# First layer's low-rank up-projection: two rounded (fp32r) passes with high and low parts stacked in the partitions, and its sum written over its input

## What was changed

`up0` is loaded twice, one copy under the other (128 partitions), and rounded to fp32r by ScalarE (`up0h`); VectorE makes the rest, `up0l`, for the first 64 partitions. The gated columns `hw0` are written twice, side by side, so that their transposes fill 128 partitions with two copies. ScalarE rounds all 128 partitions into `hw0T` (fp32r), and VectorE then overwrites the lower 64 with what the rounding left off (`hw0T_low`). `delta0` makes two fp32r products for each one of before: `up0h` with the stacked high and low parts, and `up0l` with the high part. `x1T` is now the same memory as `xT`.

```diff
--- before.py
+++ after.py
@@ -54,14 +54,16 @@
 
 
         xT = sb("xT", [P, NB, K, T])
-        x1T = sb("x1T", [P, NB, K, T])
+        x1T = xT
         base0 = sb("base0", [P, K, D])
         probe0 = sb("probe0", [P, K, Q0])
         bias0 = sb("bias0", [P, K])
         lora = sb("lora", [P, NB, 2, K, R])
         loraB = sb("loraB", [P, K, NB, R])
         warm = sb("warm", [P, D])
-        up0 = sb("up0", [E0 * R, D])
+        up0f = sb("up0f", [2 * E0 * R, D])
+        up0h = sb("up0h", [2 * E0 * R, D], fp32r)
+        up0l = sb("up0l", [E0 * R, D], fp32r)
         slots = sb("slots", [1, 2 * NB], i32)
         C_ID, C_OWN, C_LOW0 = 0, P, P + 2
         C_LOW1 = C_LOW0 + E0 * E0
@@ -77,8 +79,8 @@
         left0 = sb("left0", [P, NP, K, P])
         right0 = sb("right0", [P, NP, Q0])
         q0T = sb("q0T", [P, NP, 2, T])
-        hw0 = sb("hw0", [T, NB, E0 * R])
-        hw0T = sb("hw0T", [E0 * R, NB, T])
+        hw0 = sb("hw0", [T, NB, 2, E0 * R])
+        hw0T = sb("hw0T", [2 * E0 * R, NB, T], fp32r)
 
         mix1f = sb("mix1f", [P, K, M1])
         mix1h = sb("mix1h", [P, K, M1], fp32r)
@@ -157,7 +159,10 @@
         route0_step = sem("route0_step")
         hw0_ready = sem("hw0_ready")
         hw0T_done = sem("hw0T_done")
-        hw0T_ready = sem("hw0T_ready")
+        hw0T_hi = sem("hw0T_hi")
+        hw0T_lo = sem("hw0T_lo")
+        up0_hi = sem("up0_hi")
+        up0_lo = sem("up0_lo")
         delta0_done = sem("delta0_done")
         x1T_ready = sem("x1T_ready")
         x1n_done = sem("x1n_done")
@@ -212,7 +217,8 @@
                     sp.wait_ge(slots_in, 16)
                     load_lora(sp, "sp")
                 sp.dma_start(xT[:, 2 * j:2 * j + 2], xT_dram[:, 2 * j:2 * j + 2]).then_inc(x_in[j], 16)
-            sp.dma_start(up0[:], up0_dram).then_inc(up0_in, 16)
+            for h in range(2):
+                sp.dma_start(up0f[h * E0 * R:(h + 1) * E0 * R], up0_dram).then_inc(up0_in, 16)
 
             def load_cond(b, p):
                 s = sp.value_load(slots[0:1, bass.ds(NB + b, 1)], min_val=0, max_val=cond1_dram.shape[0] - 1)
@@ -321,7 +327,7 @@
             def hw0T_copy(h):
                 act.wait_ge(hw0T_done, h + 1)
                 nc.scalar.copy(hw0T[:, h * HB:(h + 1) * HB],
-                               hw0T_ps[h][0:E0 * R, :].rearrange("p (b t) -> p b t", b=HB)).then_inc(hw0T_ready, 1)
+                               hw0T_ps[h][:].rearrange("p (b t) -> p b t", b=HB)).then_inc(hw0T_hi, 1)
 
             def x1n_copy(b):
                 act.wait_ge(x1n_done, b + 1)
@@ -334,6 +340,8 @@
                 nc.scalar.copy(y_sb[p][:], y_ps[:]).then_inc(y_ready, 1)
 
             act.wait_ge(consts_in, 16)
+            act.wait_ge(up0_in, 32)
+            nc.scalar.copy(up0h[:], up0f[:]).then_inc(up0_hi, 1)
             cond_hi(0, 0, 0)
             cond_hi(0, 0, 1)
             exp0(0)
@@ -451,6 +459,9 @@
                                                ALU.add, ALU.mult).then_inc(q0T_ready, 2)
 
 
+
+            dve.wait_ge(up0_hi, 1)
+            TT(up0l[:], up0f[0:E0 * R], up0h[0:E0 * R].bitcast(fp32), ALU.subtract).then_inc(up0_lo, 1)
 
             def route(r, logits, nb, e, low, chain, at, low_ready, ex_ready, b):
                 def after(n):
@@ -498,10 +509,18 @@
                                                r0[h]["inv"][:].to_broadcast([T, HB, E0]),
                                                ALU.mult, ALU.mult).then_inc(route0_step, 1)
                 dve.wait_ge(route0_step, chain + 11)
-                TT(hw0[:, h * HB:(h + 1) * HB].rearrange("p b (e r) -> p b e r", r=R),
-                   q0_ps[h][:, :, E0:Q0].rearrange("p b (e r) -> p b e r", r=R),
-                   r0[h]["gate"][:].rearrange("p b (e a) -> p b e a", a=1).to_broadcast([T, HB, E0, R]),
-                   ALU.mult).then_inc(hw0_ready, 1)
+                for c in range(2):
+                    TT(hw0[:, h * HB:(h + 1) * HB, c].rearrange("p b (e r) -> p b e r", r=R),
+                       q0_ps[h][:, :, E0:Q0].rearrange("p b (e r) -> p b e r", r=R),
+                       r0[h]["gate"][:].rearrange("p b (e a) -> p b e a", a=1).to_broadcast([T, HB, E0, R]),
+                       ALU.mult).then_inc(hw0_ready, 1)
+
+            def hw0T_low(h):
+                dve.wait_ge(hw0T_hi, h + 1)
+                half = slice(E0 * R, 2 * E0 * R)
+                at = hw0T[half, h * HB:(h + 1) * HB]
+                TT(at, hw0T_ps[h][half, :].rearrange("p (b t) -> p b t", b=HB), at.bitcast(fp32), ALU.subtract
+                   ).then_inc(hw0T_lo, 1)
 
             def cond_lo(b, p, half):
 
@@ -527,11 +546,13 @@
 
             route0(0)
             cond_lo(0, 0, 0)
+            hw0T_low(0)
             cond_lo(0, 0, 1)
             x1_pair(0)
             x_lo(0, 0)
             route0(1)
             x1_pair(1)
+            hw0T_low(1)
             x_lo(1, 1)
             cond_lo(1, 1, 0)
             x1_pair(2)
@@ -647,11 +668,12 @@
                 m.then_inc(q0_done, 1)
 
             def hw0_transpose(h):
-                pe.wait_ge(hw0_ready, h + 1)
+                pe.wait_ge(hw0_ready, 2 * (h + 1))
                 if h > 0:
-                    pe.wait_ge(hw0T_ready, h)
+                    pe.wait_ge(hw0T_lo, h)
                 for b in range(HB):
-                    m = nc.tensor.transpose(hw0T_ps[h][0:E0 * R, b * T:(b + 1) * T], hw0[:, h * HB + b], ident)
+                    m = nc.tensor.transpose(hw0T_ps[h][:, b * T:(b + 1) * T],
+                                            hw0[:, h * HB + b].rearrange("p c n -> p (c n)"), ident)
                 m.then_inc(hw0T_done, 1)
 
             def x1_transpose(b):
@@ -665,12 +687,14 @@
                 m.then_inc(x1n_done, 1)
 
             def delta0(j):
-                pe.wait_ge(hw0T_ready, j // 2 + 1)
+                pe.wait_ge(hw0T_lo, j // 2 + 1)
                 for k in range(K):
                     if 0 < j < NP - 1 and k % 2 == 0:
                         pe.wait_ge(x1T_ready, 2 * (j - 1) + k // 2 + 1)
-                    last = mm(delta0_ps[j][k // 2][:, k % 2 * 2 * T:(k % 2 + 1) * 2 * T], up0[:, k * P:(k + 1) * P],
-                              hw0T[:, 2 * j:2 * j + 2], start=True, stop=True)
+                    ps = delta0_ps[j][k // 2][:, k % 2 * 2 * T:(k % 2 + 1) * 2 * T]
+                    cols = slice(k * P, (k + 1) * P)
+                    mm(ps, up0h[:, cols], hw0T[:, 2 * j:2 * j + 2], start=True, stop=False)
+                    last = mm(ps, up0l[:, cols], hw0T[0:E0 * R, 2 * j:2 * j + 2], start=False, stop=True)
                     if k % 2:
                         last.then_inc(delta0_done, 1)
 
@@ -766,7 +790,7 @@
             right_factors(2)
             hw0_transpose(0)
             right_factors(3)
-            pe.wait_ge(up0_in, 16)
+            pe.wait_ge(up0_lo, 1)
             delta0(0)
             delta0(1)
             x1_transpose(0)
```

## The computation

```python
# layer 0
c   = x @ W + b + 2.0 * (x @ lora_A[slot]) @ lora_B[slot]
g   = softmax over the top 2 of c @ Wr.T (4 experts), else 0
mid = c @ A[e].T                               # rank 16, 4 experts: 64 columns
x1  = x + 4.0 * sum_e g[e] * (mid[e] @ B[e].T) # the up-projection: 64 -> 512
# layer 1
y   = x1 @ cond_weight[slot].T
out = x1 + y @ W_base.T + b_base + top-2-of-8 low-rank experts of y
```

## The kernel as it stood

| | before |
|---|---|
| median of 3 runs | 109.51 us (108.83 to 109.7) |
| span of the profiled execution | 107.0 us |
| PE busy | 97.3 us (91%) |
| DVE busy | 66.1 us (62%) |
| ACT busy | 45.9 us (43%) |
| POOL busy | 38.6 us (36%) |
| mean granted clock of TensorE | 0.978 of full speed |
| records of `delta0`'s matmul (L672) | 32, for 16 products in the program |
| landing of `up0` | 9.2 us after its issue at 8.4 us |
| first `cond1h` cast (ACT L298) | at 19.83 us, after 7.25 us of waiting for its load |

### Its profile

One profiled execution on the slowest core, in us unless ns is written; L12 is line 12 of the kernel. 1 busy time (PEld: TensorE's weight loads), 2 busy tenths in 40 slices (PEclk: granted clock), 3 DMA queues, 4 the chain that ended last, 5 costly groups with the idle time before them and its releaser, 6 DMA issues.

```text
span 107.0 us, 1810 instructions
## 1 busy us (share of the span) xinstructions
PE 97.3 (91%) x530; PEld 80.4 (75%) x530; DVE 66.1 (62%) x194; ACT 45.9 (43%) x78; POOL 38.6 (36%) x32
## 2 busy tenths in 40 slices
PE   4999499899998999499999999999999999999950
PEld 2424388787786878398798898798798798799930
DVE  1000341487697799929769578678677777456850
ACT  0041500559744972564734824815915914420000
POOL 2420000040910194254742842843743744910000
PEclk9999958999999999999999999999999999999997
DMA  1999999995360003800183075085094002020004
GB/s 27 247 334 279 360 356 378 411 407 205 119 279 3 0 0 49 346 0 0 28 325 144 0 276 215 0 282 215 3 309 178 0 0 98 3 98 0 0 25 171
DMA packets 5224, 16.50 MB, mean 154 GB/s; under 512 B 754, under 2 KB 1650, under 8 KB 4066
## 3 DMA queue, kind: packets, MB, share of 16 engines
q1 hardware_dynamic: 3250, 13.79, 35.9%
q10 hardware_dynamic: 1872, 2.44, 6.5%
q0 software_dynamic: 96, 0.20, 0.6%
HBM read 14.32 MB, written 2.10 MB: 154 GB/s over the span
## 4 chain that ended last, share of the span: by engine, by line
PE 69%; DVE 12%; DMA 6%; SPq 4%; ACT 3%; issue 3%; DVEq 0%
PE bank L720 8%; PE bank L638 8%; PE bank L721 8%; PE bank L722 8%; PE bank L687 7%; DMA lora<-lora_dram 6%; PE bank L689 6%; PE bank L688 6%; DVE cond1l L512 4%; PE bank L672 4%; PE bank L712 2%; DVE x1T L525 2%; PE bank L702 2%; PE bank L704 2%; PE bank L703 2%
## 5 line engine op out<-in xcount | busy, mean ns | idle before, releaser
L254 POOL TENSOR_TENSOR cond1l<-cond1f,cond1h 128x512 fp32r<-128x512 f32 x8 | 12.5, 1564 | 38.1 <-ACT cond1h L298 38.1
L298 ACT CAST cond1h<-cond1f 128x1024 fp32r<-128x1024 f32 x16 | 16.6, 1049 | 9.1 <-DMA cond1f<-cond_dram 7.2
L720 PE MATMUL bank<-mix1h,yTh 128*128 128x324 f32 x60 | 18.9, 315 | 1.4 <-DVE yTl L561 1.4
L721 PE MATMUL bank<-mix1l,yTh 128*128 128x324 f32 x60 | 18.6, 311 | 0.0
L512 DVE TENSOR_TENSOR cond1l<-cond1f,cond1h 128x1024 fp32r<-128x1024 f32 (+1 forms) x16 | 17.6, 1105 | 1.6 <-ACT cond1h L298 1.3
L722 PE MATMUL bank<-mix1h,yTl 128*128 128x324 f32 x60 | 18.6, 309 | 0.0
L687 PE MATMUL bank<-cond1h,x1h 128*128 128x512 f32 x32 | 13.9, 435 | 0.2 <-DVE cond1l L512 0.2
L689 PE MATMUL bank<-cond1h,x1l 128*128 128x512 f32 x32 | 12.6, 394 | 0.0
L720 PEld LDWEIGHTS bank<-mix1h,yTh 128*128 128x128 f32 x60 | 11.3, 188 | 1.7 <-issue 1.6
L688 PE MATMUL bank<-cond1l,x1h 128*128 128x512 f32 x32 | 12.6, 392 | 0.0
L243 POOL TENSOR_TENSOR x1l<-x1T,x1h 128x512 fp32r<-128x512 f32 x6 | 8.5, 1422 | 9.6 <-ACT x1h L307 9.6
(11 more groups left out here) (83 smaller groups left out, 168.4 us busy)
## 6 DMA issues: line engine op xcount, KB each, us to landing
cond1f<-cond_dram SPq DMA_DIRECT2D x8, 1024.0 KB, 4.9
xT<-xT_dram SPq DMA_DIRECT2D x4, 512.0 KB, 7.5
out_dram<-out_sb ACTq DMA_DIRECT2D x8, 256.0 KB, 2.0
mix1f<-mix_dram SPq DMA_DIRECT2D x1, 1296.0 KB, 12.6
base<-base_dram SPq DMA_DIRECT2D x4, 256.0 KB, 4.6
up1f<-up_dram SPq DMA_DIRECT2D x1, 256.0 KB, 14.2
bias<-bias_dram SPq DMA_DIRECT2D x1, 256.0 KB, 14.2
lora<-lora_dram ACTq DMA_DIRECT2D x3, 64.0 KB, 6.7
```

The source lines that it names most:

```text
L254: nc.gpsimd.tensor_tensor(cond1l[p][:, K - 1], cond1f[p][:, K - 1], cond1h[p][:, K - 1].bitcast(fp32), ALU.subtract).then_inc(cond1_last_l ...
L298: nc.scalar.copy(cond1h[p][:, ks], cond1f[p][:, ks]).then_inc(cond1_hi, 1)
L720: mm(ps, yTh[p][:, k], mix1h[:, k, cols], start=k == 0, stop=False, skip_group_check=True)
L721: mm(ps, yTh[p][:, k], mix1l[:, k, cols], start=False, stop=False, skip_group_check=True)
```

## Forecast, written ahead of the run

Prologue path: TensorE until y_product(0), then ScalarE and VectorE. y_product(0) 0.5 to 0.7 us late and 0.2 to 0.3 us in the second half, summed as about +0.7 us, gave 110.2 us, range 109.0 to 111.4.

## Measured

Run time went up by 9.7%.

| | before | changed |
|---|---|---|
| median | 109.4 us (108.83 to 109.7) | 119.82 us (119.39 to 120.21, 4 runs) |
| ratio to before | | 1.097, 95% interval 1.091 to 1.104 |
| span of the profiled execution | 107.0 us | 117.7 us |
| mean granted clock of TensorE | 0.978 | 0.888 |

The change makes the kernel 9.7% slower by the ratio; the medians lie 10.4 us apart. TensorE is longer busy (108.1 us after 97.3), and its clock is lower. Some executions of the kernel before took up to 7% longer than its quickest one, so a ratio is taken from quick runs, each time against runs of before on the same chip. The experiments ran on two chips, each with runs of before of its own, and the changed kernel was not measured again beside them; so a difference of medians to its 119.82 us can also hold a difference between chips, and the ratio is given beside it.

The account below looks back on a forecast made before the run.

Parts of the forecast that it names:

- the price of the fp32r passes: In delta0: a 256-column pass costs about 0.12 us, two 0.24 us against 0.49 us; about 1.95 us saved per call pair.
- The cost of what was added outside TensorE: Prologue: y_product(0) 0.5 to 0.7 us late, second half 0.2 to 0.3 us more; in sum about +0.7 us.
- the first call: Ahead of the first delta0: gated multiply 0.42 us, hw0T_low about 0.69, later cond1 load some 0.35; about 1.45 us.
- the first cast of `cond1`: Prologue, ScalarE: second up0 load pushes the first cond1 load back, delaying the exponential behind its casts by some 0.35 us.
- `x1T`: Before y_product(0): needs delta0(0) alone, so it gets only half a saving and comes about 0.6 us later.
- The meeting of `x1l` with GpSimd's split of `mix1`: Before y_product(0): x1l took 1.22 us, twice the usual, beside GpSimd's mix1l; GpSimd's work moves back about 0.8 us too.
- `y_product(0)`: End of the first stage: waits for x1l as well as TensorE, so it was put 0.5 to 0.7 us late.
- quick second calls do not help: Second half: the delta0 saving lies off the path, as VectorE is busy all the time from 38.9 to 44.7 us.

## Review

### Why the prediction was wrong

The forecast was 110.2 us, a small loss: TensorE saves about 1.95 us a pair of `delta0` calls, added VectorE work eats that, and the path hardly feels either. It measured 119.82 us.

**The step that failed is the price of the fp32r passes.** The forecast took half of a 512-column pass of layer 1 (0.23 us), so 0.12 us, and 0.24 us for two. Measured were 0.31 us a pass, 0.62 us for two at full clock and 1.02 us at half clock, against 0.49 us for the plain float32 product that they replace. The saving was a loss. The layer-1 passes that served as a model all use 128 rows of the array; the new ones alternate between 128 and 64. At such a change the next weight load (0.19 us) does not start until the running product is through, so load and product add up. With both passes put on 128 rows, which leaves the order of the work as it is, a pass took 0.12 us, just the forecast's term, and the kernel 112.27 us. With the passes sorted so that rows change once every four passes, four of them took 0.67 us, as much as three quick and one slow, whether the group was of 64 or of 128 rows.

The page "TensorE: Matmul & The Clock Gate" of the Trainium skill, section "The mechanism" of its Part 3, says in its list of what overlaps that weight loads overlap running products only when their row groups differ. This case's traces disagree: loads overlapped with equal rows (one every 0.12 us, each 0.19 us long) and did not where a 64-row and a 128-row load took turns. The same section of the Trainium skill also says that a load into the background weight buffer is pulled ahead of running products; the loads with equal rows agree with that, and why a change of rows should rule it out, no run here shows.

**The main cause of the 10.4 us is this alternation together with lost clock.** With equal rows alone the kernel took 112.27 us and not 119.82, and the loss against before went from 9.7% to 3.5%. With dummy products in the waits, the kernel with alternating passes took 114.65 us and the one with equal rows 111.91 us on one chip: about 2.7 us for the alternation when only one stretch of 3.2 us at half clock is left. The rest of the loss goes with the longer stretches at half clock. The forecast had no term for the clock at all. In the changed kernel TensorE was at half clock from 30 to 40 us and from 47 to 54 us, where the kernel before was at full clock throughout. What the runs say of each ingredient:

- The wait for the low part of `hw0T` (1.1 us idle before the first call) is what the fall at 30 us hangs on: with dummy products in the waits of the changed kernel and nothing else altered, the clock stayed at 1.00 from 26 to 44 us, and the time fell from 119.82 to 114.65 us (from 9.7% to 4.0% over before). With the passes grouped the clock was at half from 29.0 us, before the first pass at 29.12 us, and with plain float32 products it fell at the end of the wait as well. But with equal rows it did not fall after the same wait, though TensorE was busy for only 1.79 of the 4 us before it. So the wait alone does not decide it, and what else does stays open.
- The thin passes (short products with the weight load in line) may keep it down: after the same wait, plain float32 products had the clock back in 3.6 us; the changed kernel had it back in 10 us, and `y_product(0)` ran mostly at half clock. But with grouped passes, three of four quick, it took 10.3 us too, so this is not shown.
- The clock also fell with no idle wait near: at 44.3 us with the waits filled, after sixteen thin passes. In the changed kernel it fell at 47 us, after twelve passes in a row, though there a wait of 0.58 us lies ahead of them. TensorE's records read as 100% busy while this happened.

**The cost of what was added outside TensorE was right in kind and small in size.** With the second load, the doubled multiply and the subtraction kept but plain float32 products, the kernel took 112.6 us, 4.0% over before; with equal rows it took 112.27 us, 3.5% over before (2.8 us in the spans). The forecast had 0.7 us, the low end of its own terms, which add up to 0.7 to 1.0. About half of it is again lost clock: plain float32 lost 1.6 us in its first two `delta0` calls (5.56 us and not 3.93), equal rows 1.4 us in a stretch from 47.3 to 50.7 us. In the equal-rows trace the first call starts 1.9 us late (27.71 after 25.80) and not 1.45, mainly since the first cast of `cond1` came at 20.64 us after 19.83 us, 0.8 us late and not 0.35. (In the profiles of the six kernels with the second load it came 0.3 to 2.2 us late; that the load is the reason was not tested by itself.) `x1T` came 1.3 us later and not 0.6: with quick passes VectorE's two adds (1.30 us) stood back to back and set its pace. The meeting of `x1l` with GpSimd's split of `mix1` happened as described (1.25 us where 0.69 is usual), and `y_product(0)` came about 1.0 us late, not 0.5 to 0.7. At the first `mix1` product that kernel is 1.4 us late (46.10 after 44.70); another 1.4 us came from a stretch at half clock behind an idle one.

**Right: quick second calls do not help.** With equal rows `delta0(2)` and `delta0(3)` together took 2.0 us and not 3.7, and `mix1` still started late, because VectorE was the busy engine there (7.00 of 7.00 us from 40 to 47 us); the TensorE time saved became idle time, and in this profile a clock drop followed it.

Part of the profiled 10.7 us stays open: 1.6 us are already lost at the first gates (22.14 after 20.52 us), where the clock was at half for longer before 20 us in code that the change leaves alone. With equal rows the same code was as quick as before (20.59 us). In all seven profiles those gates started between 20.52 and 22.14 us, so up to 1.6 us of a difference between two profiles can come from there, and some of what equal rows gave back may be this. Why it was slow in this profile was not tried.

### What to carry to other kernels

Take the price of a matmul pass from a row with the same sequence of weight shapes around it: when consecutive passes change the number of rows, add the weight load to each of them, or pad the smaller one (here the padding is a useful term of the product), or group passes of equal rows. Before adding a wait ahead of TensorE's work, look at its granted clock in neighbouring stretches: after a wait of one microsecond three of four kernels here ran 3.6 to 10 us at half clock, and with dummy products in the wait none of two did. And a faster TensorE stage in front of a VectorE-bound one gives only idle time.

### What the runs showed of the hardware

- Alternating 128-row and 64-row fp32r passes of 256 columns step by 0.31 us at full clock and 0.51 us at half clock; the same passes with equal rows step by 0.12 us.
- With weight loads in line with their products, records show TensorE busy all the time (10.00 of 10.00 us from 30 to 40 us) while the granted clock is 0.50. It can fall within such work: from 26 to 44 us the filled kernel's records read 17.93 of 18.00 us busy at a clock of 1.00, and it fell at 44.3 us.
- Useless products on a tile of zeros in two waits kept the clock at 1.00 over 18 us; the kernel took 114.65 us where it had taken 119.82 us without them (4.0% and 9.7% over before).
- While GpSimd splits a tile (1.26 us), a tiny VectorE operation with both inputs in SBUF, `w` of 128x16, took 1.22 us where 0.17 us is usual, in the kernel before (at 22.05 us), with equal rows and in the filled kernels alike. The page "SBUF — State Buffer" of the Trainium skill, section "Who interferes with whom", says that a VectorE instruction with two SBUF inputs contends with a GpSimd instruction that reads SBUF; the traces agree.
